# Preparing the weights and the modulation inside attention's block instead of in a block of its own

## The chip, the core and the metric

The kernel runs on one core of a Trainium2 chip. The core has five engines that each run a program of their own and meet only at semaphores: TensorE (PE, matrix products and transposes), VectorE (DVE), ScalarE (ACT), GpSimd (POOL) and SyncE (SP, which only issues transfers here). The metric is the device time of one execution in microseconds. A profiled execution's span runs from the first to the last instruction; its own time is a little longer.

## The reference

One transformer block over 16 sequences of 512 tokens with 128 features. `c` gives six modulation vectors per sequence; two of them become gates of at least 0.25 in size. Both halves of the block normalise, scale and shift before they compute, and gate what they add:

```python
mod = (_silu(L0_c) @ L0_wmod).reshape(L0_c.shape[0], 6, 1, -1)
sa, ca, ga, sb, cb, gb = (mod[:, 0], mod[:, 1], mod[:, 2], mod[:, 3], mod[:, 4], mod[:, 5])
ga = (2 * (ga >= 0) - 1) * jnp.maximum(jnp.abs(ga), 0.25)
gb = (2 * (gb >= 0) - 1) * jnp.maximum(jnp.abs(gb), 0.25)
h = _layernorm(x, axis=-1) * (1 + ca) + sa
x = x + ga * _L0_attn_ref(h, L0_attn_W_Q, L0_attn_W_K, L0_attn_W_V, L0_attn_W_out, L0_attn_b_out)
h = _layernorm(x, axis=-1) * (1 + cb) + sb
x = x + gb * _L0_ffn_ref(h, L0_ffn_W1, L0_ffn_b1, L0_ffn_W2, L0_ffn_b2, L0_ffn_Wr, L0_ffn_br)
```

The attention is causal with 16 heads of 64. The second half is a mixture of 8 experts with the two best weighted.

## The kernel before

The program is three blocks, and all engines meet at the end of each one before any goes on.

**The first block prepares.** SP loads the first sequence's `x`, the rows of `c`, `b1` and `b2`, `wmod`, and W_Q, W_K and W_V into `v_sb`, which holds raw weights until attention needs it for values. POOL makes the identity and the mask and loads W_out and three small vectors. PE turns the rows of `c`, `b1` and `b2` into columns (L222 to L224) and multiplies silu(c) with `wmod` (L228). DVE makes silu(c), the modulation columns (L261, L263), the gates (L267 to L270) and `bo_gated` (L274). Each weight is split in a rounded part, made by ACT (L239), and a rest, made by DVE (L278); a product of two such pairs is three matrix products.

**The second block is attention.** Each engine has its own written-out order. A prologue prepares the first sequence: DVE's `ln_stats` (L669, L673), POOL's `inv_std` (L336, L339), DVE's `ln_apply` (L681), PE's four transposes (L389), ACT's `h_evac` (L565, which needs the modulation columns) and `round_h` (L600), DVE's `rest_h` (L687), then PE's projections of the first head pair for q and k (L363 to L365), which ACT rounds (L573, L577) and DVE completes (L692, L698). Then `body(b, first, last)` runs for every sequence, with eight pairs of heads in each: scores (L416), mask and row maximum on DVE (L717), exponentials on ACT (L592), the sums' inverse on DVE (L726), the scaling on POOL (L353), transposes (L442) and the product with the values (L457) on PE. A pair's q and k are projected one pair ahead. `batches` writes the first and the last sequence out and puts the 14 between them in a hardware loop, so each engine's program holds that loop once.

**The third block is the experts' half**, built in the same way; its weights are loaded and split at its start.

Of the kernel before, what the change touches and what calls it, by code (L numbers as in the profile page):

```python
# [5 lines left out]
F32 = mybir.dt.float32  # L6
F32R = mybir.dt.float32r
ALU = mybir.AluOpType
# [4 lines left out]
P = 128  # L13
# [31 lines left out]
def adaln_moe_kernel(nc, resid, W_Q, W_K, W_V, W_out, b_out, W1, b1, W2, b2, Wr, br, c_in, wmod, out):  # L45
# [10 lines left out]
    with ExitStack() as ctx:  # L56
# [62 lines left out]
        with ExitStack() as pa:  # L119
# [30 lines left out]
            with ExitStack() as ps:  # L150

                raw_w = [v_sb[:, i, :] for i in range(3)]
                raw_wo = v_sb[:, 3, :]
                zv = probs[:, :, :, :].rearrange("p a b n -> p (a b n)")
                wmod_sb = zv[:, 0:6 * D]
                c_rows = zv[0:B, 1024:1024 + D]
                b1_rows = zv[0:E * HC, 1152:1152 + P]
                b2_rows = zv[0:E, 1600:1600 + D]
                c_cols = zv[:, 1280:1280 + B]
                e_c = zv[:, 1312:1312 + B]  # L160
                e1_c = zv[:, 1344:1344 + B]
                sig_c = zv[:, 1376:1376 + B]
                silu_c = zv[:, 1408:1408 + B]
                g_sign = [zv[:, 1440:1440 + B], zv[:, 1472:1472 + B]]
                g_mag = [zv[:, 1504:1504 + B], zv[:, 1536:1536 + B]]

                flat_w = [tuple(w[:, :] for w in pair_w) for pair_w in (wq, wk, wv)]
                flat_w.append(tuple(w[:, :, :].rearrange("p n d -> p (n d)") for w in wo))

                load_rows = sem("load_rows")  # L170
                load_w = [sem(f"load_w_{n}") for n in "qkvo"]
                w_rounded = sem("w_rounded")
                load_mod = sem("load_mod")
                load_kept = sem("load_kept")
                pool_zero = sem("pool_zero")
                pool_const = sem("pool_const")
                cols_ps = sem("cols_ps")
                exp_c = sem("exp_c")
                dve_chain = sem("dve_chain")
                cols_ok = sem("cols_ok")  # L180
                silu_ok = sem("silu_ok")
                mod_ps = sem("mod_ps")
                gates_ok = sem("gates_ok")

                with nc.Block() as block:
                    @block.sync
                    def _(sp):

                        sp.dma_start(x_all[:, 0:NT, :], resid[0].rearrange("(t p) d -> p t d", p=P)).then_inc(x_in, 16)
                        sp.dma_start(c_rows, c_in).then_inc(load_rows, 16)  # L190
                        sp.dma_start(b1_rows, b1.rearrange("e (c p) -> (e c) p", p=P)).then_inc(load_rows, 16)
                        sp.dma_start(b2_rows, b2).then_inc(load_rows, 16)
                        sp.dma_start(wmod_sb, wmod).then_inc(load_mod, 16)
                        for dst, src, load in zip(raw_w, (W_Q, W_K, W_V), load_w):
                            sp.dma_start(dst, src.rearrange("d h c -> d (h c)")).then_inc(load, 16)
                    @block.gpsimd
                    def _(pool):
                        pool.memset(ident[:, :], 0.0).then_inc(pool_zero, 1)
                        pool.memset(mask_w[:, :], 0.0).then_inc(pool_zero, 1)
                        pool.memset(neg_half[:, :], -0.5).then_inc(pool_const, 1)  # L200
                        pool.wait_ge(pool_zero, 2)
                        pool.affine_select(out=ident[:, :], in_=ident[:, :], compare_op=ALU.not_equal, fill=1.0,
                                           base=0, pattern=[[-1, P]], channel_multiplier=1).then_inc(pool_const, 1)

                        pool.affine_select(out=mask_w[:, 384:512], in_=mask_w[:, 384:512], compare_op=ALU.is_ge,
                                           fill=NEG, base=0, pattern=[[-1, P]], channel_multiplier=1)\
                            .then_inc(pool_const, 1)
                        pool.dma_start(bo_col[:, :], b_out.rearrange("(d o) -> d o", o=1)).then_inc(load_kept, 16)
                        pool.dma_start(br_b[:, :], br.partition_broadcast(P)).then_inc(load_kept, 16)
                        pool.dma_start(wr_sb[:, :], Wr).then_inc(load_kept, 16)  # L210
                        wo_v = W_out.rearrange("c (n two) d -> two c n d", two=2)
                        for half in range(2):
                            pool.dma_start(raw_wo[half * DH:(half + 1) * DH, :].rearrange("p (n d) -> p n d", n=NP),
                                           wo_v[half]).then_inc(load_w[3], 16)
                        pool.wait_ge(load_kept, 48)

                    @block.tensor
                    def _(pe):

                        pe.wait_ge(pool_const, 3)  # L220
                        pe.wait_ge(load_rows, 48)
                        pe.transpose(g_bank[:, 0:B], c_rows, ident[0:B, 0:B])  # L222
                        pe.transpose(g_bank[:, B:B + E * HC], b1_rows, ident[0:E * HC, 0:E * HC])
                        pe.transpose(g_bank[:, 64:64 + E], b2_rows, ident[0:E, 0:E]).then_inc(cols_ps, 1)  # L224
                        pe.wait_ge(silu_ok, 1)
                        pe.wait_ge(load_mod, 16)
                        for j in range(6):
                            mm = pe.matmul(s_banks[0][:, j * B:(j + 1) * B], wmod_sb[:, j * D:(j + 1) * D], silu_c,  # L228
                                           start=True, stop=True)
                        mm.then_inc(mod_ps, 1)  # L230

                    @block.scalar
                    def _(act):
                        act.wait_ge(cols_ok, 3)
                        act.activation(e_c, c_cols, ACT.Exp, scale=-1.0).then_inc(exp_c, 1)

                        for (hi, lo), raw, load, n in zip(flat_w, raw_w + [raw_wo], load_w, (1, 1, 1, 2)):
                            act.wait_ge(load, 16 * n)
                            act.activation(hi, raw, ACT.Copy).then_inc(w_rounded, 1)  # L239

                    @block.vector
                    def _(dve):
                        done = [0]

                        def link(ins):

                            done[0] += 1
                            ins.then_inc(dve_chain, 1)
                            dve.wait_ge(dve_chain, done[0])

                        dve.wait_ge(cols_ps, 1)
                        dve.tensor_copy(c_cols, g_bank[:, 0:B]).then_inc(cols_ok, 1)
                        dve.tensor_copy(b1_cols[:, :], g_bank[:, B:B + E * HC]).then_inc(cols_ok, 1)
                        dve.tensor_copy(b2_cols[:, :], g_bank[:, 64:64 + E]).then_inc(cols_ok, 1)

                        dve.wait_ge(exp_c, 1)
                        link(dve.tensor_scalar(e1_c, e_c, 1.0, None, ALU.add))
                        link(dve.reciprocal(sig_c, e1_c))
                        dve.tensor_tensor(silu_c, c_cols, sig_c, ALU.mult).then_inc(silu_ok, 1)
                        dve.wait_ge(mod_ps, 1)  # L260
                        link(dve.tensor_copy(mod_cols[:, :, :].rearrange("p j b -> p (j b)"), s_banks[0][:, 0:6 * B]))  # L261
                        for j in (1, 4):
                            link(dve.tensor_scalar(mod_cols[:, j, :], mod_cols[:, j, :], 1.0, None, ALU.add))  # L263

                        for g, j in enumerate((2, 5)):
                            raw, sign, mag = mod_cols[:, j, :], g_sign[g], g_mag[g]
                            link(dve.tensor_scalar(sign, raw, 0.0, 2.0, ALU.is_ge, ALU.mult))  # L267
                            link(dve.tensor_scalar(sign, sign, 1.0, None, ALU.subtract))
                            link(dve.tensor_tensor(mag, raw, sign, ALU.mult))
                            dve.scalar_tensor_tensor(out=gate_cols[:, g, :], in0=mag, scalar=GATE_MIN, in1=sign,  # L270
                                                     op0=ALU.max, op1=ALU.mult).then_inc(gates_ok, 1)
# [1016 lines left out]
```

## Time and profile before

| | |
|---|---|
| median of 3 runs | 2092.93 us (2092.23 to 2093.73) |
| profiled execution, its own time | 2093.37 us |
| its span | 2091.6 us |
| PE busy in the span | 2014.1 us (96%) |
| DVE busy | 1696.2 us (81%) |
| ACT busy | 1546.1 us (74%) |
| POOL busy | 722.6 us (35%) |
| mean granted clock of TensorE | 0.994 |

All times below are counted from the start of the span. The profile's own time is 1.77 us above its span and 0.44 us above the median of the runs.

### The profile page before, as it was taken

The numbers are of one execution on the slowest core, as the hardware profiler recorded it, in microseconds if no ns is written. First come the engines' busy times: TensorE is split into PE (matmuls) and PEld (weight loads), VectorE is DVE, ScalarE is ACT, GpSimd is POOL, SyncE is SP. The second block draws the span as 40 slices with busy tenths as digits, with TensorE's granted clock in tenths as the row PEclk, the third lists the DMA queues.
The fourth block names the chain that finished last, engine by engine and source line by source line (L and its number), as shares of the span: only waits on it lengthen the run. The fifth ranks groups of instructions, "written<-read, shape, count | busy, mean of one in ns | idle before, by whom it ended". The sixth has DMA issues, their size and how long they took to land. (4 is left out here: it accounts for less than half of the span.)

```text
span 2091.6 us, 46492 instructions
## 1 busy us (share of the span) xinstructions
PE 2014.1 (96%) x12751; PEld 1555.2 (74%) x12751; DVE 1696.2 (81%) x4518; ACT 1546.1 (74%) x3765; POOL 722.6 (35%) x1215
## 2 busy tenths in 40 slices
PE   4999999999999999999999999799999999999998
PEld 3777777777777777777777777578888888888887
DVE  5787887787877877877877877598888889988887
ACT  4777777777777777777777787477777777777775
POOL 2444443444444443444443443122222222222222
PEclk9999999999999999999999999899999999999999
DMA  3000000000000000000000000411111211111121
GB/s 105 26 1 1 0 0 0 0 0 0 0 0 0 0 0 0 0 0 0 0 0 0 0 1 1 121 46 46 45 45 51 76 50 50 45 45 45 45 59 38
DMA packets 41932, 49.46 MB, mean 24 GB/s; under 512 B 3176, under 2 KB 23712, under 8 KB 41888
## 3 DMA queue, kind: packets, MB, share of 16 engines
q1 hardware_dynamic: 41632, 48.41, 7.5%
q0 software_dynamic: 256, 0.53, 0.2%
q8 instruction: 20, 0.33, 0.1%
q14 instruction: 24, 0.20, 0.0%
HBM read 44.47 MB, written 4.46 MB: 23 GB/s over the span
## 5 line engine op out<-in xcount | busy, mean ns | idle before, releaser
L353 POOL TENSOR_SCALAR probs<-probs,rdenom 128x512 f32<-128x512 f32 (+3 forms) x1024 | 522.4, 533 | 721.5 <-DVE rdenom L726 721.5
L592 ACT ACTIVATE probs<-probs,neg_max 128x512 f32<-128x512 f32 (+3 forms) x1024 | 562.1, 551 | 191.9 <-DVE neg_max L717 191.9
L1046 ACT ACTIVATE hidden<-banks,b_cols 128x512 f32<-128x512 f32 x512 | 348.4, 685 | 199.0 <-PE banks L912 173.4
L717 DVE CUSTOM_DVE_ANT_0 probs<-banks,mask_w 128x512 f32<-128x512 f32 (+3 forms) x1024 | 433.3, 486 | 44.8 <-PE banks L416 44.1
L1165 DVE TENSOR_TENSOR hid_lo<-hidden,hid_hi 128x512 fp32r<-128x512 f32 x512 | 386.1, 762 | 68.9 <-ACT hid_hi L1054 56.6
L710 DVE COPY probs_T<-banks 128x512 f32<-128x512 f32 x384 | 262.8, 685 | 173.3 <-PE banks L442 171.7
L442 PE MATMUL banks<-ident,probs 128*128 128x128 f32 x2560 | 349.5, 275 | 0.5 <-DVE z_lo L730 0.5
L442 PEld LDWEIGHTS banks<-ident,probs 128*128 128x128 f32 x2560 | 291.9, 141 | 53.4 <-DVE neg_max L717 14.4
L984 POOL TENSOR_TENSOR acc<-acc,y_w 128x512 f32<-128x512 f32 x112 | 155.5, 1389 | 489.7 <-DVE y_w L1178 489.7
L457 PE MATMUL banks<-probs_T,v_sb 128*64 128x512 f32 (+3 forms) x2048 | 303.9, 439 | 9.3 <-DVE neg_max L717 5.4
L457 PEld LDWEIGHTS banks<-probs_T,v_sb 128*64 128x64 f32 x2048 | 138.9, 136 | 156.0 <-issue 123.5
L910 PE MATMUL banks<-h_hi,w_hi 128*128 128x512 f32 x512 | 207.5, 405 | 3.7 <-DVE w_lo L1151 2.6
L416 PE MATMUL banks<-k_hi,q_hi 64*128 64x512 f32 (+3 forms) x1024 | 185.3, 352 | 20.8 <-DVE probs_T L710 12.5
L923 PE MATMUL banks<-hid_hi,w_hi 128*128 128x512 f32 x512 | 199.8, 390 | 1.9 <-DVE w_lo L1151 1.9
L912 PE MATMUL banks<-h_lo,w_hi 128*128 128x512 f32 x512 | 201.0, 393 | 0.0
L911 PE MATMUL banks<-h_hi,w_lo 128*128 128x512 f32 x512 | 200.6, 392 | 0.0
L925 PE MATMUL banks<-hid_lo,w_hi 128*128 128x512 f32 x512 | 200.0, 391 | 0.0
L924 PE MATMUL banks<-hid_hi,w_lo 128*128 128x512 f32 x512 | 199.8, 390 | 0.0
L592 ACT ACTIVATION_READ_ACCUMULATOR probs<-probs,neg_max 128x1 f32 x1024 | 192.4, 188 | 0.0
L583 ACT ACTIVATE probs_T<-banks 128x512 f32<-128x512 f32 x256 | 153.0, 598 | 32.1 <-PE banks L442 32.0
L416 PE MATMUL banks<-k_hi,q_lo 64*128 64x512 f32 (+3 forms) x1024 | 168.9, 318 | 0.0
L416 PE MATMUL banks<-k_lo,q_hi 64*128 64x512 f32 (+3 forms) x1024 | 168.8, 319 | 0.0
(140 smaller groups left out, 3362.6 us busy)
## 6 DMA issues: line engine op xcount, KB each, us to landing
w_rows<-w_kept SPq DMA_DIRECT2D x128, 256.0 KB, 3.9
x_all<-in_L_attn_resid_dram SPq DMA_DIRECT2D x16, 256.0 KB, 2.8
out_dram<-y_result SPq DMA_DIRECT2D x16, 256.0 KB, 2.3
w_raw<-in_L_ffn_W_dram SPq DMA_DIRECT2D x12, 256.0 KB, 4.0
hidden<-in_L_ffn_W_dram SPq DMA_DIRECT2D x4, 256.0 KB, 6.6
v_sb<-in_L_attn_W_Q_dram SPq DMA_DIRECT2D x1, 512.0 KB, 6.1
v_sb<-in_L_attn_W_K_dram SPq DMA_DIRECT2D x1, 512.0 KB, 8.1
v_sb<-in_L_attn_W_V_dram SPq DMA_DIRECT2D x1, 512.0 KB, 11.7
```

The source lines that it names most:

```text
L353: pool.tensor_scalar(part, part, rdenom[:, p % 2, 4 * h + r:4 * h + r + 1], 1.0, ALU.mult, ALU.mult)\
L416: mm = pe.matmul(S_BANK[u][h][:, at:at + n], q[own, p % 2, rows], k[own, p % 2, 0:n], start=start, stop=stop)
L442: mm = pe.transpose(T_BANK[u][:, at:at + P], probs[:, p % 2, h, src:src + P], ident[:, :])
L457: mm = pe.matmul(z_bank[h * DH:(h + 1) * DH, c * P:S], v_sb[:, c, hc:hc + DH], probs_T[:, h, KEY_AT[c]:KEY_AT[c] + n], start=(c == 0), sto ...
L592: act.activation(part, part, ACT.Exp, bias=neg_max[:, p % 2, col:col + 1], scale=-1.0, accum_out=denom[:, p % 2, col:col + 1]).then_inc(p_ ...
L710: dve.tensor_copy(dst, src).then_inc(t_dve, 1)
L717: dve.tensor_tensor_reduce(out=probs[:, p % 2, h, at:at + n], in0=S_BANK[u][h][:, col:col + n], in1=mask_w[:, 512 - n:512], scale=-SCALE, ...
L910: pe.matmul(banks[:, c, :], w1_hi[:, e, cols], h2_hi[:, :], start=True, stop=False)
L911: pe.matmul(banks[:, c, :], w1_lo[:, e, cols], h2_hi[:, :], start=False, stop=False)
L912: pe.matmul(banks[:, c, :], w1_hi[:, e, cols], h2_lo[:, :], start=False, stop=True)\
L1046: act.activation(hidden[:, e % 2, c, :], banks[:, c, :], ACT.Gelu, bias=b1_cols[:, e * HC + c:e * HC + c + 1]).then_inc(hid, 1)
L1165: dve.tensor_tensor(hid_lo[:, e % 2, c, :], full, hi.bitcast(F32), ALU.subtract)\
```

## The change

The first block is gone. Its work stands in attention's block, each part at the place of each engine's program where it is first needed:

- SP issues `c` first, then `x`, `wmod`, W_Q, W_K, W_V, and `b1` and `b2` last; then it goes on to prefetch `x`.
- POOL makes its constants, computes the first `inv_std`, and only then issues W_out and the three small loads.
- PE transposes `c`, then the first sequence's rows, then multiplies with `wmod`, then projects q and k when their weights are split, then transposes `b1` and `b2`. W_V and W_out are waited for in the first two pairs of heads.
- ACT rounds W_Q ahead of `h_evac`, W_K behind `round_h`, W_V behind `round_k`, W_out behind the first pair of heads.
- DVE splits W_Q and W_K in the prologue, W_V behind the first pair's masks, and there the gates too; W_out is split at the end of that pair. In the gates each link is a wait that stands alone with a `nop` (`link_alone`).
- The scratch of the preparation lies in the second half of `probs`, which the second pair of heads is the first to write.

Counted in the built programs, waits and `nop`s included, DVE's loop over the 14 sequences begins behind 326 instructions before and now. ACT's begins behind 153 before and 150 now, PE's behind 559 and 558, POOL's behind 108 and 102.

On PE, the program from its first instruction to the first scores, before:

```order
L222 MATMUL banks<-ident,probs 128x16
L223 MATMUL banks<-ident,probs 128x32
L224 MATMUL banks<-ident,probs 128x8
L228 MATMUL banks<-probs 128x16 x6
L185 UNCONDITIONAL_BRANCH
L359 UNCONDITIONAL_BRANCH
L389 MATMUL banks<-ident,xn 128x128 x4
L363 MATMUL banks<-h_hi,wq_hi 128x512
L364 MATMUL banks<-h_hi,wq_lo 128x512
L365 MATMUL banks<-h_lo,wq_hi 128x512
```

and now, where L482 turns `c`, L321 the rows of `x`, L487 is the product with `wmod`, L295 to L297 are the projections of q and k, and L495 and L496 turn `b1` and `b2`:

```order
L482 MATMUL banks<-ident,probs 128x16
L321 MATMUL banks<-ident,xn 128x128 x4
L487 MATMUL banks<-probs 128x16 x6
L295 MATMUL banks<-h_hi,wq_hi 128x512
L296 MATMUL banks<-h_hi,wq_lo 128x512
L297 MATMUL banks<-h_lo,wq_hi 128x512
L295 MATMUL banks<-h_hi,wk_hi 128x512
L296 MATMUL banks<-h_hi,wk_lo 128x512
L297 MATMUL banks<-h_lo,wk_hi 128x512
L495 MATMUL banks<-ident,probs 128x32
L496 MATMUL banks<-ident,probs 128x8
```

The product with `wmod` now stands behind the transposes of the first sequence.

On DVE, from the first instruction to the first pair's masks, now (L744 copies `c`, L632 and L636 are the statistics, L747 to L750 make silu, L644 normalises, L753 to L755 are the modulation columns, L729 splits a weight, L650, L655 and L661 are the rests of h, q and k):

```order
L632 BN_STATS stats<-x_all 128x6 x4
L636 BN_AGGR meanvar<-stats 128x2 x4
L747 TENSOR_SCALAR probs<-probs 128x16
L748 RECIPROCAL probs<-probs 128x16
L750 TENSOR_TENSOR probs<-probs 128x16
L644 TENSOR_SCALAR xn<-x_all,meanvar,rstd 128x128 x4
L753 COPY mod_cols<-banks 128x96
L754 TENSOR_SCALAR mod_cols<-mod_cols 128x16
L755 TENSOR_SCALAR mod_cols<-mod_cols 128x16
L729 TENSOR_TENSOR wq_lo<-v_sb,wq_hi 128x1024
L650 TENSOR_TENSOR h_lo<-hf,h_hi 128x512
L729 TENSOR_TENSOR wk_lo<-v_sb,wk_hi 128x1024
```

Statistics, silu, modulation and the first two splits are now one sequence in front of the rest of h and of q.

On DVE, behind the last mask of the first pair of heads, where before the rests of q and k for the next pair followed at once (L717 the mask, L692 and L698 the rests, L726 the inverse of the sums):

```order
L717 ISA neg_max 128x1
L692 TENSOR_TENSOR q_lo<-banks,q_hi 128x512
L698 TENSOR_TENSOR k_lo<-banks,k_hi 128x512
L726 RECIPROCAL rdenom<-denom 128x8
L717 ISA probs,neg_max<-banks,mask_w 128x512
```

there now stand a split and the gates (L734 to L741), and a further split in front of the next masks:

```order
L729 TENSOR_TENSOR wv_lo<-v_sb,wv_hi 128x1024
L734 TENSOR_SCALAR probs<-mod_cols 128x16
L735 TENSOR_SCALAR probs<-probs 128x16
L736 TENSOR_TENSOR probs<-mod_cols,probs 128x16
L737 SCALAR_TENSOR_TENSOR gate_cols<-probs 128x16
...
L741 TENSOR_SCALAR bo_gated<-gate_cols,bo_col 128x16
L655 TENSOR_TENSOR q_lo<-banks,q_hi 128x512
L661 TENSOR_TENSOR k_lo<-banks,k_hi 128x512
L689 RECIPROCAL rdenom<-denom 128x8
L729 TENSOR_TENSOR wo_lo<-v_sb,wo_hi 128x1024
```

Ten instructions moved in between the masks and the rests, and one in between the sums' inverse and the next masks.

The diff at its core:

```diff
-                with nc.Block() as block:
-                    @block.sync
-                    def _(sp):
...
+                    sp.dma_start(c_rows, c_in).then_inc(load_c, 16)
+                    sp.dma_start(x_all[:, 0:NT, :], resid[0].rearrange("(t p) d -> p t d", p=P)).then_inc(x_in, 16)
+                    sp.dma_start(wmod_sb, wmod).then_inc(load_mod, 16)
+                    for dst, src, load in zip(raw_w, (W_Q, W_K, W_V), load_w):
+                        sp.dma_start(dst, src.rearrange("d h c -> d (h c)")).then_inc(load, 16)
+                    sp.dma_start(b1_rows, b1.rearrange("e (c p) -> (e c) p", p=P)).then_inc(load_b, 16)
+                    sp.dma_start(b2_rows, b2).then_inc(load_b, 16)
                     batches(sp, body)
...
+                    pool.wait_ge(pool_const, 1)
                     inv_std(0)
+                    wo_v = W_out.rearrange("c (n two) d -> two c n d", two=2)
+                    for half in range(2):
+                        pool.dma_start(raw_wo[half * DH:(half + 1) * DH, :].rearrange("p (n d) -> p n d", n=NP),
+                                       wo_v[half]).then_inc(load_w[3], 16)
...
+                    pool.wait_ge(load_kept, 48)
...
                             scores(b, p, 0, begin, young)
+                            if begin:
+                                pe.wait_ge(b_ok, 1)
                             scores(b, p, 2, begin, young)
...
+                            if first and p < 2:
+                                pe.wait_ge(w_split, 3 + p)
                             if now:
                                 values(b, p, 0, now[0])
...
+                    h_transposes(0)
+                    pe.wait_ge(silu_ok, 1)
+                    pe.wait_ge(load_mod, 16)
...
+                    pe.wait_ge(w_split, 1)
+                    project_q(0, 0)
+                    pe.wait_ge(w_split, 2)
+                    project_k(0, 0)
...
+                    round_weights(0)
+                    act.wait_ge(mod_ok, 1)
                     h_evac(0)
                     round_h(0)
+                    round_weights(1)
                     round_q(0, 0, False)
                     round_k(0, 0)
+                    round_weights(2)
...
+                            if begin:
+                                round_weights(3)
...
+                    def link_alone(ins):
+
+                        done[0] += 1
+                        ins.then_inc(dve_chain, 1)
+                        wait_alone(dve, dve_chain, done[0])
...
                             mask_and_max(b, p, 1, 1)
+                            if begin:
+                                split_weights(2)
+                                gates()
...
                             invert_sums(b, p)
+                            if begin:
+                                split_weights(3)
```

## Rows read from the trace of the kernel before

**Rows 1.** Busy time by stage: window, length, engines, granted clock, DMA share, GB/s.

```profile
0.00:19.60 19.60, 3.17 (x15) 3.03 (x15) 7.90 (x22) 5.61 (x6) 4.68 (x14) 1.00 0.56 142
19.60:31.50 11.90, 4.05 (x10) 2.56 (x10) 4.34 (x15) 2.60 (x4) 1.24 (x2) 1.00 0.30 88
...
188.00:1223.00 1035.00, 1014.55 (x7529) 755.46 (x7529) 818.86 (x2565) 804.59 (x2306) 435.90 (x850) 1.00 0.00 0
```

**Rows 2.** Transfers of the first 16 us: issuer, KB, us from issue to landing.

```profile
v_sb<-in_L_attn_W_V_dram SPq DMA_DIRECT2D x1, 512.0 KB, 11.7
...
x_all<-in_L_attn_resid_dram SPq DMA_DIRECT2D x1, 256.0 KB, 2.8
```

**Rows 3.** Timeline, first block: start, duration, engine, line, idle before and its releaser.

```profile
0.74 0.44 SPq L189 DMA_DIRECT2D x_all<-in_L_attn_resid_dram  x1
...
2.23 0.37 SPq L192 DMA_DIRECT2D probs<-in_L_ffn_b_dram  x1
...
4.36 0.25 PE L222 MATMUL banks<-ident,probs 16*128 16x16 f32 x1 [4.36 <-DMA probs<-in_L_ffn_b_dram]
...
6.99 2.71 PE L228 MATMUL banks<-probs 128*128 128x16 f32 x12 [2.17 <-DMA probs<-in_L_wmod_dram]
...
9.74 0.26 DVE L261 COPY mod_cols<-banks 128x96 f32<-128x96 f32 x1 [3.59 <-PE banks L228]
10.04 0.38 DVE L263 TENSOR_SCALAR mod_cols<-mod_cols 128x16 f32<-128x16 f32 x2
10.45 0.17 DVE L267 TENSOR_SCALAR probs<-mod_cols 128x16 f32<-128x16 f32 x1
...
11.67 1.06 ACT L239 ACTIVATE wk_hi<-v_sb 128x1024 fp32r<-128x1024 f32 x1 [1.44 <-DMA v_sb<-in_L_attn_W_K_dram]
...
11.88 0.23 DVE L274 TENSOR_SCALAR bo_gated<-gate_cols,bo_col 128x16 f32<-128x16 f32 x1
...
18.12 1.22 DVE L278 TENSOR_TENSOR wo_lo<-v_sb,wo_hi 128x1024 fp32r<-128x1024 f32 x1
```

**Rows 4.** Timeline, attention's prologue to the first scores.

```profile
19.87 0.87 DVE L669 BATCH_NORM_STATS2 stats<-x_all 128x6 f32<-128x128 f32 x4 [0.53 <-PEq L185]
...
22.57 1.11 DVE L681 TENSOR_SCALAR xn<-x_all,meanvar,rstd 128x128 f32<-128x128 f32 x4 [1.55 <-POOL rstd L339]
...
23.74 1.12 PE L389 MATMUL banks<-ident,xn 128*128 128x128 f32 x4 [14.04 <-DVE xn L681]
24.90 0.78 ACT L565 ACTIVATE hf<-banks,mod_cols 128x512 f32<-128x512 f32 x1 [7.19 <-PE banks L389]
25.71 0.63 ACT L600 ACTIVATE h_hi<-hf 128x512 fp32r<-128x512 f32 x1
...
28.56 0.63 PE L363 MATMUL banks<-h_hi,wk_hi 128*128 128x512 f32 x1
...
31.55 0.49 PE L416 MATMUL banks<-k_hi,q_hi 64*128 64x512 f32 x2 [1.50 <-DVE k_lo L698]
```

**Rows 5.** Timeline, first pair of heads: last mask to the next pair's first.

```profile
35.95 0.08 DVE L717 DVE_READ_ACCUMULATOR2_ANT neg_max<- 128x1 f32 x1
...
37.40 0.69 DVE L692 TENSOR_TENSOR q_lo<-banks,q_hi 128x512 fp32r<-128x512 f32 x1 [1.37 <-ACT q_hi L573]
...
38.86 0.69 DVE L698 TENSOR_TENSOR k_lo<-banks,k_hi 128x512 fp32r<-128x512 f32 x1 [0.77 <-ACT k_hi L577]
...
39.65 0.50 PE L416 MATMUL banks<-k_hi,q_hi 64*128 64x512 f32 x2 [1.89 <-issue]
...
40.76 0.69 DVE L717 CUSTOM_DVE_ANT_0 probs<-banks,mask_w 128x512 f32<-128x512 f32 x1 [1.10 <-PE banks L416]
```

**Rows 6.** Busy time and granted clock just behind those scores.

```profile
41.00:44.40 3.40, 3.40 (x19) 3.06 (x16) 3.40 (x17) 2.91 (x9) 2.93 (x7) 0.50 0.29 82
```

**Rows 7.** Instruction packets from 31 to 187 us; all packets from 187 to 1223.

```profile
q8 instruction: 9, 0.15, 0.4%
...
DMA packets 0, 0.00 MB, mean 0 GB/s; under 512 B 0, under 2 KB 0, under 8 KB 0
```

More of the change, by code:

```diff
@@ L147, in adaln_moe_kernel @@
             rdenom = sa("rdenom", [P, 2, 8])
[L150 to L183, printed above, removed]
-                with nc.Block() as block:
-                    @block.sync
-                    def _(sp):
[L189 to L271, printed above, removed]
-                        dve.wait_ge(gates_ok, 1)
-                        dve.wait_ge(load_kept, 48)
-                        link(dve.tensor_scalar(bo_gated[:, :], gate_cols[:, 0, :], bo_col[:, :], None, ALU.mult))
-                        for i, ((hi, lo), raw) in enumerate(zip(flat_w, raw_w + [raw_wo])):
-                            dve.wait_ge(w_rounded, i + 1)
-                            link(dve.tensor_tensor(lo, raw, hi.bitcast(F32), ALU.subtract))
@@ new lines, in adaln_moe_kernel @@
+            raw_w = [v_sb[:, i, :] for i in range(3)]
+            raw_wo = v_sb[:, 3, :]
+            zv = probs[:, 1, :, :].rearrange("p b n -> p (b n)")
+            wmod_sb = zv[:, 0:6 * D]
+            c_rows = zv[0:B, 1024:1024 + D]
+            b1_rows = zv[0:E * HC, 1152:1152 + P]
+            b2_rows = zv[0:E, 1600:1600 + D]
+            c_cols = zv[:, 1280:1280 + B]
+            e_c = zv[:, 1312:1312 + B]
+            e1_c = zv[:, 1344:1344 + B]
+            sig_c = zv[:, 1376:1376 + B]
@@ new lines, in adaln_moe_kernel @@
+            load_mod = sem("load_mod")
+            load_kept = sem("load_kept")
+            pool_zero = sem("pool_zero")
+            pool_const = sem("pool_const")
+            c_ps, b_ps = sem("c_ps"), sem("b_ps")
+            exp_c = sem("exp_c")
+            dve_chain = sem("dve_chain")
+            c_ok = sem("c_ok")
+            silu_ok = sem("silu_ok")
+            mod_ok = sem("mod_ok")
+            mod_ps = sem("mod_ps")
+            gates_ok = sem("gates_ok")
+            b_ok = sem("b_ok")
@@ L282, in adaln_moe_kernel @@
+            w_split = sem("w_split")
             qk_ps = sem("qk_ps")
@@ new lines, in split_weights, with gates @@
+                    def split_weights(i):
+                        (hi, lo), raw = flat_w[i], (raw_w + [raw_wo])[i]
+                        dve.wait_ge(w_rounded, i + 1)
+                        dve.tensor_tensor(lo, raw, hi.bitcast(F32), ALU.subtract).then_inc(w_split, 1)
+                    def gates():
+                        for g, j in enumerate((2, 5)):
+                            raw, sign, mag = mod_cols[:, j, :], g_sign[g], g_mag[g]
+                            link_alone(dve.tensor_scalar(sign, raw, 0.0, 2.0, ALU.is_ge, ALU.mult))
+                            link_alone(dve.tensor_scalar(sign, sign, 1.0, None, ALU.subtract))
+                            link_alone(dve.tensor_tensor(mag, raw, sign, ALU.mult))
+                            dve.scalar_tensor_tensor(out=gate_cols[:, g, :], in0=mag, scalar=GATE_MIN, in1=sign,
+                                                     op0=ALU.max, op1=ALU.mult).then_inc(gates_ok, 1)
+                        dve.wait_ge(gates_ok, 1)
+                        dve.wait_ge(load_kept, 48)
+                        link(dve.tensor_scalar(bo_gated[:, :], gate_cols[:, 0, :], bo_col[:, :], None, ALU.mult))
```

61 lines of the change are left out of this document (57 added, 4 removed).

## The prediction

> **What bounds the kernel now.** I read the stages first, then the timeline of the first 45 us, then the transfers. The stages show that PE sets the time almost everywhere: in the hardware loop it is busy 1014.55 of 1035 us [rows 1]. What is different is the start. In the first 19.6 us PE works 3.17 us, and in the next 11.9 us 4.05 us [rows 1]: nothing is full there, and one operation waits for the last. Two chains stand one behind the other. The first block ends with the split of W_out at 18.12 + 1.22 = 19.34 us [rows 3], which attention's first pair of heads does not read; the second block begins at 19.87 us with statistics of an x that had landed at 0.74 + 2.8 = 3.54 us [rows 2 to 4]. So 16 us of a ready transfer lie unused, and the first scores start at 31.55 us [rows 4]. Behind the start nothing is tied to a fixed time: every later stage follows the one before, so what the start gives is kept, unless the stages themselves change.
>
> **The start, rebuilt step by step.** The two chains now run side by side and meet at ACT's h_evac.
> - c is issued first and needs about 2.13 us (b2: issued 2.23, PE starts on it at 4.36 [rows 3]), so PE turns it at about 2.9 us. x is issued one place later, half a microsecond behind its 0.74 [rows 3], at about 1.24, and lands at 4.04 (+2.8 [rows 2]).
> - Statistics start at 4.1. From their start to the start of normalising it was 22.57 - 19.87 = 2.70 us [rows 4], most of it POOL's two instructions. DVE makes silu in that time. Normalising starts at 6.80, PE's transposes 1.17 later at 7.97, and they last 1.12, to 9.09 [rows 4].
> - The product with wmod stands behind them on PE. Its 2.71 us [rows 3] are therefore on the path, though silu and wmod have long been there: it ends at 11.80. DVE's copy and the two additions take 10.42 - 9.74 = 0.68 us and start 0.04 behind the product [rows 3]: 12.52. h_evac starts at 12.55, not at 24.90.
> - From h_evac to the first scores it was 31.55 - 24.90 = 6.65 us [rows 4]. In this stretch one weight is new on the path. W_K is rounded by ACT only behind h_hi, which ends 25.71 + 0.63 - 24.90 = 1.44 behind h_evac's start, at 13.99 [rows 4]; +1.06 for ACT and +1.22 for DVE [rows 3] is 16.3 with the hand-over. PE would want it 28.56 - 24.90 = 3.66 us behind h_evac, at 16.21 [rows 4]. So it costs 0.15. W_Q is rounded before h_evac, while ACT waits, and split at 13.8, before the rest of h at 14.7: nothing. The transposes of b1 and b2 and the copies of them lie beside the rounding of k: nothing. W_V's rounding (1.06) lies between k and the first exponentials, where ACT had no work.
> - First scores: 12.55 + 6.65 + 0.15 = 19.35 us. That is 12.2 us earlier.
>
> **What the first pair of heads now carries.** The last mask ended at 36.03, k's rest at 39.55, and the next scores began at 39.65, 3.62 us behind the mask [rows 5]. In this stretch DVE had 1.37 + 0.77 = 2.14 us idle [rows 5]. Into it now go the split of W_V, 1.22, and the gates, 10.45 to 12.11 = 1.66 us in the first block [rows 3], with a nop in each link that no row prices; its bounds are nothing and 0.1 us for each of six, and I take 0.05, so 0.3. That is 3.2 us into 2.1 us: the rests of q and k, and with them the next scores, come 1.0 us late. PE's value products wait for W_V's split and start 1.2 us late, but PE sat idle 1.89 us ahead of the next scores [rows 5], so they end in time. The split of W_out, 1.22 us, stands between the sums' inverse and the next masks, where DVE waited 1.10 us for scores [rows 5]; I take 0.1 for what sticks out. ACT rounds W_out in its own wait for the next masks. POOL's wait for its small loads is over by about 17 us, long before its first scaling. Sum: 1.1 us later, with bounds of 0.3 (the delay swallowed in the second pair, where PE has a queue of its own work) and 3.2 (all of the added work exposed).
>
> **What else moves.** The barrier between the blocks (19.34 to 19.87) is in the 12.2 already. SP's prefetch of x now begins at 4 us, behind the weights on its own queue; W_out has a smaller start but 15 us until it is wanted. W_V was the last to land, at 4.00 + 11.7 = 15.7 us [rows 2]; it is now wanted at about 18.7. [...]
>
> **The sum.** -12.2 + 1.1 = -11.1 us. Against the profiled execution, 2093.37, that is 2082.3; its time stood 0.44 above the median of the runs, so for the median 2081.8 us. Its own range is 2079 to 2085.
>
> **Rivals.**
> 1. *Weights come too late.* ACT rounds W_Q in front of h_evac, so if the transfers share the wires evenly instead of finishing in the order of issue, W_Q lands with the last. With all of them at 15.2 us (W_V's 15.7 less the places gained in the queue), h_evac starts at 16.3 instead of 12.55: +3.7, 2085.5 us. Against it: W_K was there at 11.67 in the trace and W_V only at 15.7 [rows 2, 3], so they finish in order. 6%.
> 2. *PE stays at half clock for longer.* The first pairs of heads leave PE idle 1 us longer than before. If the drop [rows 6] lasts two such stretches or comes once more, +1.7 to +3.4: 2084.5 us. 8%.
> 3. *The gain doesn't arrive.* Later work would have to wait for something that does not move. PE's idle time in the loop is 2% [rows 1], so it waits for nothing outside. I see no such thing. 2092.9 us, 4%.
> 4. [...] 5%.
>
> [...]
>
> **How the numbers follow.** The forecast has 77%, the rivals 6, 8, 4 and 5%. The range takes the forecast's own bounds and rivals 1 and 2, and leaves out 3 and 4: 2079 to 2086.5 us. What a measurement of this kernel can tell from no change is about 0.2%, 4.2 us: faster means below 2088.7. That holds for the forecast and rivals 1 and 2, 91%; the same is rival 3, 4%; slower is rival 4, 5%.
>
> **What would show it.** In the profile of the changed kernel the first scores (L348) should start at 19.3 us, h_evac (L515) at 12.5 with the modulation columns (L755) as its releaser, and the product with wmod (L487) should follow on the transposes without a gap. W_K's split (L729) should end within 0.3 us of PE's wish for it. The second pair's scores should start 9.2 us behind the first pair's, not 8.1. The loop should show no instruction packets and PE as busy as now. The prediction is wrong if h_evac waits for a weight, if the second pair's scores come more than 10.5 us behind the first's, or if the loop's PE share falls by over 0.1%, which is 1 us of its 1035.

## The result and the profile after

The changed kernel takes 2082.03 us (median of 4, 2081.84 to 2083.39) against 2093.17 us of the kernel before (median of 4, 2092.23 to 2093.73). The ratio is 0.995, with a 95% interval of 0.9935 to 0.9965: faster by 0.5%, 11.1 us. The profiled execution took 2082.01 us, its span is 2080.2 us, 11.4 us less than before.

The timeline of the start, from the profile of the changed kernel (start, duration, engine, line, operation, and in brackets the idle time before it and what ended that). It answers to [rows 3, 4]:

```profile
2.57 0.25 PE L482 MATMUL banks<-ident,probs 16*128 16x16 f32 x1 [2.57 <-DMA probs<-in_L_c_dram]
...
4.15 0.88 DVE L632 BATCH_NORM_STATS2 stats<-x_all 128x6 f32<-128x128 f32 x4 [1.11 <-DMA x_all<-in_L_attn_resid_dram]
...
6.82 1.18 DVE L644 TENSOR_SCALAR xn<-x_all,meanvar,rstd 128x128 f32<-128x128 f32 x4 [0.95 <-POOL rstd L252]
8.05 1.12 PE L321 MATMUL banks<-ident,xn 128*128 128x128 f32 x4 [5.23 <-DVE xn L644]
...
8.96 2.58 PE L487 MATMUL banks<-probs 128*128 128x16 f32 x12
9.00 1.06 ACT L572 ACTIVATE wq_hi<-v_sb 128x1024 fp32r<-128x1024 f32 x1 [5.71 <-DMA v_sb<-in_L_attn_W_Q_dram]
...
12.08 0.17 DVE L755 TENSOR_SCALAR mod_cols<-mod_cols 128x16 f32<-128x16 f32 x1
...
12.29 0.78 ACT L515 ACTIVATE hf<-banks,mod_cols 128x512 f32<-128x512 f32 x1 [2.23 <-DVE mod_cols L755]
...
14.71 1.23 DVE L729 TENSOR_TENSOR wk_lo<-v_sb,wk_hi 128x1024 fp32r<-128x1024 f32 x1 [0.25 <-ACT wk_hi L572]
...
16.01 0.77 PE L295 MATMUL banks<-h_hi,wk_hi 128*128 128x512 f32 x1
...
19.14 0.80 PE L348 MATMUL banks<-k_hi,q_hi 64*128 64x512 f32 x2 [1.20 <-DVE k_lo L661]
```

The statistics now wait for x itself. The product with `wmod` (L487) follows the transposes (L321) with no gap, and `hf` (L515) waits 2.23 us for the modulation columns: this is the chain. The first scores start at 19.14 instead of 31.55 us, 12.41 us earlier.

The same view of the first pair of heads, from its last mask on, answers to [rows 5]:

```profile
24.45 0.08 DVE L680 DVE_READ_ACCUMULATOR2_ANT neg_max<- 128x1 f32 x1
24.45 1.22 DVE L729 TENSOR_TENSOR wv_lo<-v_sb,wv_hi 128x1024 fp32r<-128x1024 f32 x1
...
25.59 0.17 DVE L734 TENSOR_SCALAR probs<-mod_cols 128x16 f32<-128x16 f32 x1
...
26.91 0.18 DVE L734 TENSOR_SCALAR probs<-mod_cols 128x16 f32<-128x16 f32 x1 [0.31 <-issue]
...
27.86 0.23 DVE L741 TENSOR_SCALAR bo_gated<-gate_cols,bo_col 128x16 f32<-128x16 f32 x1
...
28.13 0.69 DVE L655 TENSOR_TENSOR q_lo<-banks,q_hi 128x512 fp32r<-128x512 f32 x1
28.74 0.68 DVE L661 TENSOR_TENSOR k_lo<-banks,k_hi 128x512 fp32r<-128x512 f32 x1
...
29.52 0.51 PE L348 MATMUL banks<-k_hi,q_hi 64*128 64x512 f32 x2 [2.13 <-DVE q_lo L655]
...
30.65 0.69 DVE L680 CUSTOM_DVE_ANT_0 probs<-banks,mask_w 128x512 f32<-128x512 f32 x1
```

DVE has no idle time that this view marks from the last mask to the rest of k but 0.31 us inside the gates. The gates take 25.59 to 28.09, 2.5 us. The second pair's scores come 10.38 us behind the first's, where it was 8.10 [rows 4, 5].

The lead over the kernel before, read off the first mask or scores of each stage: 12.4 us at the first scores, 10.1 at the second pair's (29.52 against 39.65), 10.6 at the third and fourth pairs', 10.9 from the fifth pair to the tenth, 10.5 near the end of attention (a rest of q at 1296.72 and 1286.20), 11.4 at the end of the span. Part of what the first pair loses comes back right behind it, 0.5 us: PE's granted clock was 0.50 from 41.0 to 44.4 us before [rows 6] and has no such stretch after its second pair's scores now. That this is the cause is not shown: the kernel with plain links in the same place has no such stretch either, and its second pair is not shorter (28.49 to 37.35 us, scores to scores). The last 0.9 us came in the experts' half; the mean granted clock over 65 us around its start was 0.89 instead of 0.87. Single executions of one kernel scatter by as much.

PE's pace in the first pair needs a second look. The products of 512 columns in the first scores are 0.43 us apart now (19.70 and 20.13) and were 0.23 us apart before (31.86 and 32.09): about half the pace, although the column of the granted clock reads 1.00 in both places. Where that column reads 0.50 before, from 41.0 to 44.4 us [rows 6], such products are 0.43 us apart too (43.61 and 44.04). Where this text speaks of the half clock in a kernel's first pair, it means this spacing, and by the full clock 0.23 us. It differs between executions too. The kernel with 14 satisfied waits added on DVE (below) has the same work on PE and starts its scores at nearly the same time, and its profile shows them at the full clock:

```profile
18.98 0.50 PE L348 MATMUL banks<-k_hi,q_hi 64*128 64x512 f32 x2 [1.28 <-DVE k_lo L661]
19.30 0.41 PE L348 MATMUL banks<-k_hi,q_lo 64*128 64x512 f32 x2
19.53 0.41 PE L348 MATMUL banks<-k_lo,q_hi 64*128 64x512 f32 x2
```

The hardware loop is what it was. Busy time of 900 us of it, engines as in [rows 1], before and now, and the packets of all queues there, changed kernel, as in [rows 7]:

```profile
300.00:1200.00 900.00, 882.18 (x6552) 656.80 (x6551) 713.05 (x2236) 701.46 (x2012) 379.48 (x741) 1.00 0.00 0
...
300.00:1200.00 900.00, 882.33 (x6546) 657.01 (x6542) 711.64 (x2229) 701.66 (x2012) 380.51 (x739) 1.00 0.00 0
```

```profile
DMA packets 0, 0.00 MB, mean 0 GB/s; under 512 B 0, under 2 KB 0, under 8 KB 0
```

### The profile page after: what moved, and what is told of

Read it like the earlier page. It is cut to its first block and busy times, and to the rows that moved or that the text cites. A ratio compares the mean times of both kernels' runs of the same rounds, so it can differ in the third digit from the quotient of the medians.

```text
span 2080.2 us, 46485 instructions
## 1 busy us (share of the span) xinstructions
PE 2013.7 (97%) x12751; PEld 1554.9 (75%) x12751; DVE 1693.2 (81%) x4518; ACT 1546.7 (74%) x3765; POOL 725.3 (35%) x1215
## 5 line engine op out<-in xcount | busy, mean ns | idle before, releaser
L348 PE MATMUL banks<-k_hi,q_hi 64*128 64x512 f32 (+3 forms) x1024 | 186.2, 353 | 20.5 <-DVE probs_T L673 12.4
```

Of the source, the lines that this page charges most:

```text
L348: mm = pe.matmul(S_BANK[u][h][:, at:at + n], q[own, p % 2, rows], k[own, p % 2, 0:n], start=start, stop=stop)
```

## The experiments

All are edits of the changed kernel. Times are medians; each is compared with the kernel before on its own chip (2093.2 to 2093.5 us).

**Is the product with `wmod` on the chain only because of its place?**

```diff
                     pe.transpose(g_bank[:, 0:B], c_rows, ident[0:B, 0:B]).then_inc(c_ps, 1)
-                    h_transposes(0)
                     pe.wait_ge(silu_ok, 1)
...
                     mm.then_inc(mod_ps, 1)
+                    h_transposes(0)
```

> The product with wmod stands ahead of the first sequence's transposes on PE; nothing else differs from the changed kernel. Theory A (the start is the chain statistics, transposes, wmod product, modulation columns, h_evac, first scores; the product is on it only because of its place): the product starts at about 5.9 us, ends at 8.6, the transposes end at 9.7, h_evac starts at 10.1 behind W_Q's rounding (9.00 + 1.06) instead of 12.29, first scores at 17.0 instead of 19.14, the whole 2.1 us faster, about 2080. Theory B (the start is set by the landing of the weights or by DVE's sequence, and the product is hidden anyway): first scores within 0.3 us of 19.14, same time.

2079.51 us (2077.66 to 2079.91), ratio 0.9934 [0.9917, 0.995], 2.5 us below the changed kernel's median. Its timeline:

```profile
5.62 2.74 PE L486 MATMUL banks<-probs 128*128 128x16 f32 x12 [2.76 <-DVE probs L750]
...
8.20 1.09 PE L321 MATMUL banks<-ident,xn 128*128 128x128 f32 x4
...
9.74 0.76 ACT L515 ACTIVATE hf<-banks,mod_cols 128x512 f32<-128x512 f32 x1
...
16.57 0.50 PE L348 MATMUL banks<-k_hi,q_hi 64*128 64x512 f32 x2 [1.24 <-DVE k_lo L661]
```

`hf` starts 2.55 us earlier, directly behind W_Q's rounding, and the first scores 2.57 us earlier (0.3 of it is x, which landed sooner in this execution: statistics at 3.85). Theory A holds; the start is that chain, and the product's place cost over 2 us. The profiled execution is the fastest of the four, 1.9 us below their median, and its first scores ran at the full clock, 0.23 us apart; the others may not have.

**How much is the order of need worth?**

```diff
-                    round_weights(0)
+                    for i in range(4):
+                        round_weights(i)
                     act.wait_ge(mod_ok, 1)
                     h_evac(0)
...
-                    split_weights(0)
+                    for i in range(4):
+                        split_weights(i)
                     rest_h(0)
```

> One block as in the changed kernel, but all four weights are rounded and split ahead of h_evac and of the rest of h, as in the kernel before. Theory A (what pays is that the preparations and the first sequence's chain overlap at all; the order of need is worth only the late weights): W_out lands at about 14.5 us, h_evac starts at 15.6 instead of 12.3, first scores at 22.2 to 22.5, the first pair of heads is 1.2 us shorter without W_V's split, the whole about 2 us slower than the changed kernel, 2084. Theory B (the order of need makes most of the gain): 2088 or more.

2084.11 us (2083.74 to 2084.42), ratio 0.9955 [0.9938, 0.9972]: 2.1 us above the changed kernel. The timeline:

```profile
14.13 1.06 ACT L572 ACTIVATE wo_hi<-v_sb 128x1024 fp32r<-128x1024 f32 x1 [1.43 <-DMA v_sb<-in_L_attn_W_out_dram]
15.10 0.76 ACT L515 ACTIVATE hf<-banks,mod_cols 128x512 f32<-128x512 f32 x1
...
21.79 0.79 PE L348 MATMUL banks<-k_hi,q_hi 64*128 64x512 f32 x2 [1.20 <-DVE k_lo L658]
```

First scores 2.65 us later, a first pair 1.3 us shorter (scores to scores 9.10 instead of 10.38). So of the 11 us, about 9 come from running the two chains side by side, and at most 2 come from the order of need. Up to the second pair's scores this kernel is 1.4 us behind the changed one (30.89 against 29.52). Another 0.5 us is lost in the second pair, where PE's granted clock was 0.50 for a while, as it was before [rows 6] and is not in the changed kernel:

```profile
32.00:34.00 2.00, 2.00 (x18) 1.88 (x16) 1.99 (x8) 1.26 (x5) 2.00 (x5) 0.50 0.44 126
```

**Is the longer first pair a matter of PE's clock?** Ten transposes of the identity fill PE's idle time ahead of the first projection; nobody reads them.

```diff
+                    for _ in range(10):
+                        pe.transpose(q_bank[:, 0:P], ident[:, :], ident[:, :])
                     pe.wait_ge(w_split, 1)
                     project_q(0, 0)
```

> Ten transposes of the identity into q's bank are added on PE between the wmod product and the first projection, in 3.06 us of idle time; their result is overwritten and not read. Theory A (the first pair of heads is 2.3 us longer than before because PE still runs at half its clock until 25.3 us, where before it ran at full clock from 30.75, 0.8 us ahead of its first scores): the clock is full well before 19 us, the last mask comes 4.5 us behind the first scores instead of 5.4, the second pair's first mask comes at 29.7 instead of 30.65, the whole about 1 us faster. Theory B (it is DVE's added work alone that lengthens the first pair): the clock may be full but the second pair's first mask stays at 30.65 within 0.2.

2081.61 us (2080.75 to 2082.52), ratio 0.9944 [0.9927, 0.996]: no difference that these runs can tell. The first scores still ran at half clock (0.66 us a piece), as did the projections (0.63). The expectation's premise, a full clock before 19 us, did not come about, so this run alone decides little. Two others decide, whose first scores ran at the full clock. With the product moved, the second pair's scores come 9.50 us behind the first's:

```profile
26.07 0.50 PE L348 MATMUL banks<-k_hi,q_hi 64*128 64x512 f32 x2 [2.14 <-DVE q_lo L655]
```

Its gates take 2.5 us as in the changed kernel, so the half clock is worth 10.38 - 9.50 = 0.9 us. With 14 waits added on DVE, it is 9.09 us (18.98 to 28.07). There the 0.31 us of idle time inside the gates is gone, and they take 2.1 us; so that gap is worth 0.4 us, and what is left over the 8.10 us of before, 1.0 us, is DVE's added work. Both theories are true in part: 2.3 = 1.0 + 0.4 + 0.9. From mask to mask one sees less of the clock (9.48 against 9.70 us), because the first mask, 1.81 us behind the first scores instead of the 1.13 with the product moved, is late itself.

**What do the `nop`s in the gates' links do?** Two runs: plain links, once with the loop where that puts it, and once with six satisfied waits in DVE's idle time to bring the loop back to its place.

```diff
-                        wait_alone(dve, dve_chain, done[0])
+                        dve.wait_ge(dve_chain, done[0])
```

> The links of the gates wait in the next instruction, as in the kernel before, so six instructions fewer stand ahead of DVE's loop, which begins behind 320 instead of 326. Theory A (the place of the loop costs nothing; a link alone costs 0.07 us more than a plain one): the gates take 1.7 us instead of 2.5, the first pair of heads is up to 0.8 us shorter, the pass of the loop stays at 80.3 us, the whole 0 to 0.8 us faster. Theory B (the place of DVE's loop matters): the pass of the loop changes by 0.3 us or more, the whole by 4 us or more.

2167.41 us (2166.37 to 2168.63), ratio 1.0354 [1.0336, 1.0371]: slower than the kernel before by 74 us. The gates took 1.66 us instead of 2.5 as Theory A says, but Theory B holds by far. The same two views as above, of this kernel:

```profile
300.00:1200.00 900.00, 839.42 (x6088) 617.16 (x6088) 661.47 (x2074) 650.54 (x1862) 355.72 (x690) 0.97 0.00 0
```

```profile
DMA packets 51, 0.42 MB, mean 0 GB/s; under 512 B 0, under 2 KB 0, under 8 KB 0
...
q14 instruction: 51, 0.42, 0.2%
```

and the longest waits in the same 900 us (who waited for whom, total, times, longest):

```profile
DVE probs L680 <- issue: 50.3, 10, 5.2
PE banks L389 <- DVE neg_max L680: 48.1, 10, 5.0
```

Where there was no packet, there are now 51, all instructions, 8 KB each. Ten times, once in each pass, DVE stands still for 5 us for nothing that the profile shows, and PE behind it. PE got through 6088 products where it had got through 6546. One such stop, and PE's granted clock (the last column but two) before and behind it:

```profile
355.80 0.69 DVE L680 CUSTOM_DVE_ANT_0 probs<-banks,mask_w 128x512 f32<-128x512 f32 x1 [5.14 <-issue]
```

```profile
350.00:356.00 6.00, 2.15 (x24) 1.89 (x24) 0.85 (x2) 0.42 (x1) 4.05 (x8) 1.00 0.01 3
358.00:360.00 2.00, 2.00 (x8) 0.73 (x6) 1.18 (x8) 1.64 (x6) 0.00 (x0) 0.50 0.00 0
```

Behind the idle time the granted clock fell to 0.50, for 3 to 7 us, in each of the ten passes. So a return costs more than the stop itself, 6.6 us (below) against 5.

> Plain links in the gates, with six satisfied waits put into DVE's idle time ahead of the modulation columns instead, so that its loop begins behind 326 again. Theory A (the 85 us of the run with plain links come from the loop's place alone): the pass is 80.3 us again, and the shorter gates give back 0.5 to 0.8 us: 2081.3. Theory B (something in the plain links themselves slows the loop): 2165.

```diff
+                    for _ in range(6):
+                        wait_alone(dve, ln_rstd, 1)
                     dve.wait_ge(mod_ps, 1)
```

2081.57 us (2081.23 to 2081.94), ratio 0.9945 [0.9928, 0.9961], no packets in the loop. Six instructions of no work are worth 85.8 us, 6.6 for each of the loop's 13 returns. The plain links themselves gave 0.5 us against the changed kernel, which is near the scatter.

**Which other places cost?** The same waits, 14 and 24 of them, in the changed kernel.

> The changed kernel with 14 more satisfied waits in DVE's idle time ahead of the modulation columns, so that its loop begins behind 340 instructions instead of 326. [...] Theory B (any other place than 326 costs): a pass of 85 us or more and over 2150.

> The same with 24 waits, the loop begins behind 350. [...]

With 340 instructions ahead of the loop 2081.11 us (2080.53 and 2081.69), no packets. With 350 ahead 2114.93 us (2114.83 and 2115.03), ratio 1.0104 [1.0084, 1.0125], and 55 packets in the 900 us:

```profile
300.00:1200.00 900.00, 859.97 (x6350) 639.31 (x6349) 690.32 (x2166) 680.47 (x1950) 368.03 (x718) 0.99 0.00 1
```

```profile
DMA packets 55, 0.45 MB, mean 1 GB/s; under 512 B 0, under 2 KB 0, under 8 KB 0
```

So 326 and 340 are free, 320 and 350 are not, and not the same: 85.8 / 13 = 6.6 us a return at 320, 33.8 / 13 = 2.6 at 350. Theory B of the run at 340, that any other place than 326 costs, does not hold. At both places that cost, the packets are of 8 KB (0.42 MB in 51, 0.45 in 55) and come five a pass. Part of the difference in price is PE's clock. At 320 it fell to 0.50 behind every stop, at 350 in 3 of 11 passes. Added up over the 900 us, the time lost to the half clock is 24 us at 320 and 5 us at 350, an estimate from the granted clock in steps of 2 us: 2.3 and 0.5 us a pass. The rest is the stop itself, 5 us at 320 and, by PE's longest wait for a mask, 2.6 us at 350. Why the stops differ stays open, and so does what makes a place costly: the runs show these four places and none between them.

**Does the place of ACT's loop count too?** 60 satisfied waits while ACT waits for W_Q.

```diff
                     act.activation(e_c, c_cols, ACT.Exp, scale=-1.0).then_inc(exp_c, 1)
+                    for _ in range(60):
+                        wait_alone(act, c_ok, 1)
```

> The changed kernel with 60 satisfied waits in ACT's program while it waits for W_Q, so that its loop begins behind 210 instead of 150. [...] Theory B (only DVE's loop, as the longer one, is sensitive): no packets, 2082.

2082.61 us (2082.36 and 2082.86), like the changed kernel, but with packets:

```profile
DMA packets 56, 0.46 MB, mean 1 GB/s; under 512 B 0, under 2 KB 0, under 8 KB 0
...
q14 instruction: 56, 0.46, 0.2%
```

Theory B is right on the time and wrong on the packets. With ACT's loop at this place instructions are fetched anew in each pass, five packets a pass, and it costs nothing that the time shows, 2082.61 against 2082.03 us. ACT waits for DVE's masks in every pair, 136 us of the 900 here and 132 in the changed kernel; that the fetches lie in these waits is likely and not shown. So the packets alone do not tell the price.

**Can the gates leave the first pair?** First to the ends of the fifth and sixth pairs, with their scratch in `attn_T` and the loop kept behind 326.

```diff
                                 split_weights(2)
-                                gates()
...
                                 evac_T(*prev, 4, False)
+                            if first and p in (4, 5):
+                                gates(p - 4)
```

> The gates stand at the end of the fifth and the sixth pair of the first sequence instead of behind the first pair's masks, their scratch in attn_T, the loop behind 326. Theory A (the gates' 2.5 us between the masks and the rests of q and k set the first pair's length): the second pair's scores come 8.6 us behind the first's instead of 10.4, bounded then by ACT's rounding of k, and the whole is 1.5 us faster, 2080.5, if DVE's slack in the later pairs takes the gates. Theory B (the first pair's length is set by PE's half clock or by W_V's split alone): 10 us or more, same time.

2084.74 us (2084.03 to 2085.56), ratio 0.996 [0.9946, 0.9974]: slower than the changed kernel by 2.7 us, where 1.5 us faster was expected. The scores behaved as Theory A says (19.02 and 27.82, 8.80 us apart). But the split of W_out now waited 1.12 us for ACT's rounding and pushed the next masks back, PE's granted clock was 0.50 from 34 to 36 us, in the second pair, and the later pairs had no room. The gates at the end of the fifth pair:

```profile
67.50 0.17 DVE L734 TENSOR_SCALAR attn_T<-mod_cols 128x16 f32<-128x16 f32 x1
67.77 0.41 DVE L735 TENSOR_SCALAR attn_T<-attn_T 128x16 f32<-128x16 f32 x1
68.28 0.23 DVE L736 TENSOR_TENSOR attn_T<-mod_cols,attn_T 128x16 f32<-128x16 f32 x1
68.63 0.35 DVE L737 SCALAR_TENSOR_TENSOR gate_cols<-attn_T 128x16 f32<-128x16 f32 x1
69.01 0.64 DVE L742 TENSOR_SCALAR bo_gated<-gate_cols,bo_col 128x16 f32<-128x16 f32 x1
69.89 0.69 DVE L680 CUSTOM_DVE_ANT_0 probs<-banks,mask_w 128x512 f32<-128x512 f32 x1 [0.24 <-DVE bo_gated L742]
```

The next masks wait for `bo_gated` instead of for scores; the lead over the kernel before fell by 2.1 us there and by 1.1 at the next pair's end.

Then into the waits of the start: one gate between the rests of q and k, the other behind `b2`'s copy, `bo_gated` alone in the first pair, W_out rounded in the prologue, plain links, the product with `wmod` first, the loop behind 326.

```diff
                     rest_q(0, 0)
+                    gates(0)
                     rest_k(0, 0)
...
                     dve.tensor_copy(b2_cols[:, :], g_bank[:, 64:64 + E]).then_inc(b_ok, 1)
+                    gates(1)
...
                     round_weights(2)
+                    round_weights(3)
...
                                 split_weights(2)
-                                gates()
+                                gated_bias()
```

> The wmod product ahead of the transposes, plain links, one gate between the rests of q and k of the prologue and the other behind b2's copy, where DVE waited 0.72 and 1.10 us, bo_gated alone behind the first pair's masks, W_out rounded in the prologue behind W_V, the loop behind 326. Theory A (each piece fits into a wait of the start, where the later pairs have none): first scores at 16.7 us, the second pair's first mask 8.2 us behind the first's instead of 9.7, the whole 1.3 us faster than with the wmod product moved alone: 2078.2. Theory B (DVE's work in front of the second pair is not what sets its start, or the added rounding of W_out delays the first exponentials): the second pair's first mask stays 9.3 us or more behind, 2079.5 or more.

2078.3 us (2077.87 to 2078.99, 5 runs), ratio 0.9927 [0.9913, 0.9941]. The second pair's first mask comes 8.09 us behind the first's (27.50 and 19.41), as in the kernel before. From scores to scores it is 8.81 us against 8.10 (17.60 and 26.41); the first scores ran at half clock here, 0.43 us apart. In the profiled execution `wmod` took 5.2 us to land instead of 3.1, and the product waited for it, so its first scores were at 17.60 and not at 16.7.

> The same with nine transposes of the identity on PE in its idle time ahead of the first projection, their result overwritten. Theory A (the projections and first scores still run at half clock for want of earlier work): the clock is full by 13 us, first scores at 15.6 to 16.3, 0.4 to 1 us faster, 2077.5. Theory B (when the clock becomes full is not decided by this work, or it collides with the projections): within 0.3 us of the kernel without it.

```diff
+                    for _ in range(9):
+                        pe.transpose(q_bank[:, 0:P], ident[:, :], ident[:, :])
                     pe.wait_ge(w_split, 1)
```

2077.43 us (2077.07 to 2078.45, 5 runs), ratio 0.9923 [0.991, 0.9937]: the fastest of all, 4.6 us below the changed kernel, though its distance from the run without the transposes, 0.9 us, is inside both intervals. Busy time and clock of its start:

```profile
9.40:12.00 2.60, 2.11 (x10) 1.74 (x9) 1.79 (x3) 2.28 (x3) 0.62 (x2) 1.00 1.08 274
12.00:16.00 4.00, 2.58 (x8) 1.48 (x8) 3.00 (x7) 2.28 (x5) 0.00 (x0) 1.00 0.40 99
16.00:20.00 4.00, 3.73 (x25) 3.53 (x26) 2.93 (x16) 2.28 (x6) 0.00 (x0) 0.57 0.23 69
```

The projection of k ran at full clock (0.50 us at 13.39, against 0.77; its products 0.23 us apart), and then, behind 1.69 us of idle PE, the clock was half again in the first scores (16.60 and 17.02, 0.42 us apart). What was won in one place was partly handed back in the next.

## Why the prediction was right, and where it was not

The time forecast was 2081.8 us and the measured one 2082.03; the change was forecast at -11.1 us and came out at -11.1. The mechanism of the start is shown. That the sum is so near is luck in part, as some of its steps were off and made up for each other. By its steps:

- *The two chains side by side, first scores at 19.35.* Right, and shown: 19.14, with `hf` at 12.29 instead of 12.55, and the product with `wmod` on the chain, which the run with the product moved confirms by over 2 us. The terms taken from the trace of before (2.70, 1.17, 1.12, 2.71 us) held within 0.13 us each, and from `hf` to the first scores it was 6.85 us for 6.65 + 0.15.
- *W_K costs 0.15.* Right. Its split ended at 15.94, and PE began k at 16.01, 3.7 us behind `hf` as before. But it began behind a wait: k's second product follows the first after 0.57 us (16.58), as q's does behind its wait after 0.56 (14.60 and 15.16), where it was 0.43 us before (28.56 and 28.99) and in the kernel with all weights prepared ahead. That is 0.14 us.
- *The first pair 1.0 to 1.1 us longer.* It is 2.3. The term for DVE's work was right: at the full clock and without the gap in the gates it is 1.0 us. Two things came on top. The gates took 2.5 us and not the 1.96 that was assumed, of which 0.3 us for the six `nop`s was the author's guess, from no row. A link with a wait of its own is spaced 0.28 us from the next (25.59 and 25.87) and a plain one 0.21 (25.41, 25.61 and 25.82 in the run with six waits), which gives the 2.1 us of the run with 14 waits; the other 0.4 us is a gap between the two gates that no view explains and that was not there when DVE's program was 14 instructions longer. And PE ran at half clock in the first scores, which cost 0.9 us.
- *The clock.* The sum has no term for it, and its range, 2079 to 2085, is wider than the first pair's bounds of 0.3 and 3.2 alone would make it (2081.0 to 2083.9). What is beyond them was the author's estimate, which no run shows as such, and it was needed. The half clock fell on the first pair, where it had not been before, and cost 0.9 us; the half-clock stretch of [rows 6] did not come back, and the second pair was 0.5 us shorter than before. The two nearly cancel, so a sum without the clock came out right by luck, if the second goes back to the clock at all. With the 0.9 us that were gained in the experts' half and that no term foresaw, this is why the sum was nearer than its terms.
- *The weights.* W_Q landed at 9.0, W_K at 11.2 and W_V at 13.2 us, in order and ahead of need; the first rival had no part.
- *The loops' place.* With ACT's loop moved by 3 instructions, PE's by 1 and POOL's by 6 there are no packets in the loop, as the forecast had it, and the 5% for slower did not come. But no packets in the loop of the kernel before [rows 7] say nothing of another place. The runs show that a start 6 instructions ahead of DVE's 326 costs 6.6 us a return and 86 us in all, and one 24 behind it 2.6 and 34. The large packets of [rows 7] took some 1.1 us each (nine in 0.4% of 16 engines for 156 us), so one exposed packet a pass would have been priced at a sixth of what the return at 320 costs. The runs edit the changed kernel; the kernel before has the same count, but other places were not tried in it. All this did not decide here because the changed kernel has as many instructions ahead of DVE's loop as the one before, which the six waits of their own in the gates bring about at a price of some 0.5 us.

Not tried: which of POOL's and PE's places would cost, why the stop at 320 is twice that at 350, and what decides whether the first scores find the full clock.

## What to carry to other kernels

When preparations and a first stage meet only at a barrier, draw both as chains and look for the first instruction that truly needs both; the gain can be summed from the trace of before, engine by engine, but a small product queued behind the wrong neighbour is a link of the chain too (here 2.5 us). Work that is moved out of the start belongs into a wait that the trace shows. Here the waits of the start were cheaper to fill than the pairs behind them: with the gates at the ends of the fifth and sixth pairs the kernel was 2.7 us slower than the changed one (2084.74 against 2082.03), with them in the waits of the start (and W_out rounded there) 1.2 us faster than with the product moved alone (2078.3 against 2079.51). After any edit ahead of a hardware loop, count the instructions in front of it and look for instruction packets inside it: 320 instead of 326 in front brought 51 packets in 900 us and 85.8 us on VectorE, while 210 instead of 150 on ScalarE brought 56 and no time. And before a stage's length is put down to an engine's work, compare the spacing of PE's products in it: the same work differed by 0.9 us here between two executions.

## What the hardware showed that was not expected

- With VectorE's loop of 363 instructions behind 320 or 350 instructions, packets of instructions came in each pass, five of 8 KB (51 and 55 in 900 us), and with it behind 326 or 340 none. The price was 6.6 and 2.6 us a return. With ScalarE's loop behind 210 instead of 150 they came too (56 in 900 us), at no price that the time shows (2082.61 us against 2082.03).
- After a stop of 5 us in the loop TensorE's granted clock fell to 0.50 and stayed there for 3 to 7 us, in every pass; where its wait for the masks was 2.6 us at most, it fell to 0.50 in 3 of 11 passes.
- In the start of both kernels (28 to 30 us before, 19 to 21 us now) the column of the granted clock read 1.00 while products of 512 columns were 0.43 us apart and not 0.23: the spacing has to be read beside it.
- In the fastest kernel, behind 1.69 us of idle time ahead of its first scores, TensorE's clock, full at the projection of k, fell to half again (mean 0.57 from 16 to 20 us): the clock that was full early was not kept through the next wait.
- VectorE's instructions on 16 columns took 0.17 to 0.23 us in the gates of the changed kernel, while GpSimd computed nothing, and 0.17 to 0.64 us at 67 to 70 us, while GpSimd's scaling ran (66.89 to 71.0 us). Whether the one makes the other longer is not shown.
- The landing of the same 384 KB of `wmod` took from 3.1 us (the product moved) to 5.2 us (the gates in the waits of the start), in kernels with the same transfers ahead of it; in the changed kernel it took 4.0.
